# Row-filtered 3x3 convolution: two 18-row sets of four forms per image become one 28-row set of six forms

**Profiler page.** One profiled execution on the slowest core, in us unless ns is written; L12 is line 12 of the kernel. 1 busy time (PEld: TensorE's weight loads), 2 busy tenths in 40 slices (PEclk: granted clock), 3 DMA queues, 4 the chain that ended last, 5 costly groups with the idle time before them and its releaser, 6 DMA issues.

```text
span 103.9 us, 2073 instructions; the slowest of 8 cores (102.9 to 103.9 us)
## 1 busy us (share of the span) xinstructions
PE 88.4 (85%) x654; PEld 63.4 (61%) x654; DVE 78.2 (75%) x117; ACT 74.3 (71%) x100; POOL 54.0 (52%) x40
## 2 busy tenths in 40 slices
PE   0009876599999999999998999999999999899960
PEld 0009752378866668857884777488748865648550
DVE  4683974988999778976799399858894951992980
ACT  2346474787999598799898989998889519906160
POOL 5220293039999369206922399298026998133500
PEclk9999999769999999999999999999999999999999
DMA  1979999998120304015001700340034000420165
GB/s 23 279 155 294 327 319 322 333 328 286 47 110 0 117 0 199 0 75 235 0 0 37 276 5 3 157 159 0 0 149 163 0 0 6 199 110 0 65 255 188
DMA packets 3898, 13.56 MB, mean 131 GB/s; under 512 B 432, under 2 KB 1072, under 8 KB 3504
## 3 DMA queue, kind: packets, MB, share of 16 engines
q1 hardware_dynamic: 3888, 13.44, 38.4%
HBM read 7.01 MB, written 6.42 MB: 129 GB/s over the span
## 4 chain that ended last, share of the span: by engine, by line
PE 59%; DVE 9%; issue 8%; DMA 8%; POOL 6%; ACT 6%; SPq 1%; DVEq 0%; ACTq 0%; POOLq 0%
PE rows L873 27%; PE rows L926 15%; PE mid L911 15%; DMA xt<-in_x 8%; POOL pairs L393 3%; DVE stats L706 2%; DVE prest L658 2%; POOL pairs L390 2%; ACT phead L514 2%; PE mid L811 1%; DVE pairs L651 1%; ACT unused L451 1%; ACT rows L499 1%; ACT xn L488 1%; DVE wclip L729 1%
## 5 line engine op out<-in xcount | busy, mean ns | idle before, releaser
L873 PE MATMUL rows<-head,wT 128*128 128x280 f16 (+2 forms) x144 | 36.5, 291 | 2.1 <-DVE rest L759 2.1
L873 PE MATMUL rows<-rest,wT 128*128 128x280 f16 (+2 forms) x144 | 36.3, 291 | 0.0
L390 POOL TENSOR_TENSOR pairs<-xt 128x1008 f32<-128x1008 f32 x8 | 20.7, 2593 | 11.1 <-DVE wclip L729 6.1
L658 DVE SCALAR_TENSOR_TENSOR prest<-pairs,scale,phead 128x2016 f16<-128x2016 f32 x8 | 22.8, 2849 | 3.4 <-ACT phead L514 3.4
L926 PE MATMUL rows<-phead,wF 128*128 128x280 f16 (+1 forms) x96 | 21.6, 272 | 0.0
L926 PE MATMUL rows<-prest,wF 128*128 128x280 f16 (+1 forms) x96 | 21.6, 272 | 0.0
L911 PE MATMUL mid<-phead,wF 128*128 128x504 f16 x48 | 18.1, 377 | 0.8 <-issue 0.5
L873 PEld LDWEIGHTS rows<-head,wT 128*128 128x128 f16 x144 | 14.6, 101 | 6.8 <-issue 2.8
L911 PE MATMUL mid<-prest,wF 128*128 128x504 f16 x48 | 18.1, 377 | 0.0
L514 ACT ACTIVATE phead<-pairs,scale 128x2016 f16<-128x2016 f32 x8 | 15.8, 1974 | 3.0 <-POOL pairs L393 2.5
L318 POOL TENSOR_TENSOR rest<-xn,head 128x616 f16<-128x616 f32 x6 | 8.0, 1328 | 18.1 <-ACT xn L488 18.1
(11 more groups left out here) (99 smaller groups left out, 113.9 us busy)
## 6 DMA issues: line engine op xcount, KB each, us to landing
xt<-in_x SPq DMA_DIRECT2D x3, 1568.0 KB, 18.4
out<-xt SPq DMA_DIRECT2D x7, 504.0 KB, 2.9
out<-xt SPq DMA_DIRECT2D x7, 280.0 KB, 2.2
xt<-in_x SPq DMA_DIRECT2D x2, 392.0 KB, 9.1
xt<-in_x SPq DMA_DIRECT2D x1, 588.0 KB, 7.8
out<-xt SPq DMA_DIRECT2D x2, 252.0 KB, 2.7
packed<-in_weights SPq DMA_DIRECT2D x1, 290.0 KB, 4.1
packed<-in_weights SPq DMA_DIRECT2D x1, 288.0 KB, 4.1
```

The source lines that it names most:

```text
L390: gp.tensor_tensor(pairs[:, k % RING, 0:SROWS, :].rearrange("p r w -> p (r w)"), xt[:, i, (lo - 1) * W:(hi - 1) * W], xt[:, i, (lo + 1) * ...
L658: dve.scalar_tensor_tensor(words(prest, u), pairs[:, k % RING, :, :], scale[:, i, :], words(phead, u), ALU.mult, ALU.subtract).then_inc(pr ...
L873: ins = pe.matmul(rows[u % 2][:, b, 0:r1 * W - r0 * W], wT[:, tap, :], part[:, e % 2, r0 + dy:r1 + dy, dx:dx + W], start=(tap == 0 and par ...
```

**Starting point.**

| | before |
|---|---|
| time, median of 3 runs | 104.84 us (104.74 to 114.71) |
| time of the profiled execution | 105.45 us |
| its span on the slowest core | 103.9 us |
| TensorE matmuls (PE) busy | 88.4 us, 654 matmuls |
| VectorE (DVE) busy | 78.2 us |
| ScalarE (ACT) busy | 74.3 us |
| GpSimd (POOL) busy | 54.0 us |
| share of PE in the chain that ended last | 59% |

**Computes.**

```python
def _gn(v, G=32, eps=1e-05):
    g = v.reshape(B_, G, C_ // G, H_, W_)
    m = jnp.mean(g, axis=(2, 3, 4), keepdims=True)
    s = jnp.var(g, axis=(2, 3, 4), keepdims=True)
    return ((g - m) / jnp.sqrt(s + eps)).reshape(v.shape)

def _L0_conv_ref(x, w, gamma, beta, mean, var):
    fact = gamma * jax.lax.rsqrt(var + EPS)
    ws = w * fact[:, None, None, None]
    delta = jnp.max(jnp.abs(ws), axis=(1, 2, 3), keepdims=True) / QMAX
    wq = _quant_ste(ws, delta)              # round to 8-bit steps of delta
    y = conv(x, wq, 3x3, padding 1)
    bias_q = round((beta - mean * fact) / delta) * delta
    y = y + bias_q[None, :, None, None]
    return jnp.where(y >= 0, y, SLOPE * y)

x = x + _L0_conv_ref(_gn(x), w, gamma, beta, mean, var)   # x: 32 x 128 x 56 x 56, f32
```

**Modification.** Each image now has edges of 14 rows and one set of 28 rows, in 7 groups of four rows (`QUADS`). A set takes six forms, each a combination of row steps (`steps`, row r+1 minus row r-1) with its own combined filter (`FORM_TAPS`); four output rows are recovered from the six products with the factors 1, 2, 4 and 8. Forms 1 to 4 share one PSUM bank each and are used once per image (`evict`, `odd`, `even`, the four shares), forms 5 and 6 are added by `join`. VectorE takes the row steps of images 1 to 3 (GpSimd those of image 0), builds all forms and their rests, and combines the products, reading at most one operand of each combination from PSUM. GpSimd keeps the rests of the edges after image 0 and adds the set's branch to the input for images 0 and 1. The edges go piece by piece (7 rows, 392 columns) through two banks, and the lists of all engines are written out anew. The scale that lifts the f16 words (`LIFT`) goes from 256 to 64.

```diff
-LIFT = 256.0
+LIFT = 64.0
...
-FORMS = 4
-PAIRS = 9
-SROWS = 2 * PAIRS
-SETS = 2
-RING = 4
-POOL_SETS = (5, 6)
+QUADS = 7
+SROWS = 4 * QUADS
+FORMS = 6
+TIMES = 24.0
+TOP, BOTTOM = 0, 1
+FORM_TAPS = ((-4.0, -4.0, -4.0), (-4.0, 4.0, -4.0), (1.0, 2.0, 4.0), (1.0, -2.0, 4.0), (6.0, 0.0, 0.0), (0.0, 0.0, 24.0))
+FORM_BANK = (0, 2, 1, 3, 4, 5)
+EDGE_BANKS = (6, 7)
+MEAN_BANK, SQUARE_BANK = 4, 5
 def conv_block(nc, x, weights, out):
@@ -47,86 +52,38 @@
...
+            eng.tensor_tensor(steps[:, i % RING, :, :].rearrange("p r w -> p (r w)"), xt[:, i, (LO + 1) * W:(HI + 1) * W],
+                              xt[:, i, (LO - 1) * W:(HI - 1) * W], ALU.subtract).then_inc(steps_ok[i], 1)
...
+            take_steps(gp, 0)
...
+            group_scale(1)
+            subtract_head(gp, 1, TOP)
+            group_scale(2)
+            subtract_head(gp, 1, BOTTOM)
+            subtract_head(gp, 2, TOP)
+            subtract_head(gp, 2, BOTTOM)
+            group_scale(3)
+            add_set(gp, 0, 0)
+            add_set(gp, 0, 1)
+            add_set(gp, 1, 0)
+            subtract_head(gp, 3, TOP)
+            add_set(gp, 1, 1)
+            subtract_head(gp, 3, BOTTOM)
...
+            def evict(i):
+                act.wait_ge(form_done[0], i + 1)
+                act.wait_ge(form_done[1], i + 1)
+                if i:
+                    act.wait_ge(plus_ok, 2 * i)
+                    act.wait_ge(minus_ok, 2 * i)
+                act.activation(first[:, :, :], ps[:, 0:2, 0:NF], ACT.Copy).then_inc(first_ok, 1)
+            def bend(i):
+                y = branch[:, i % RING, :]
+                act.wait_ge(joined, i + 1)
+                act.wait_ge(share_ok, 3 * (i + 1))
+                act.activation(y, y, ACT.Prelu, bias=ybias[:, :], scale=fscale[:, :], alpha=SLOPE).then_inc(bent, 1)
...
+            sums(1)
+            filters(2)
+            edge_head(0, BOTTOM)
+            affine(0, 0)
+            form_head(0, 1)
+            form_head(0, 0)
+            centres(1)
+            affine(0, 1)
+            squares(1)
+            affine(0, 2)
+            sums(2)
+            variance(1)
+            form_head(0, 2)
+            group_shift(1)
+            centres(2)
+            edge_head(1, TOP)
+            evict(0)
+            normalise(1, TOP)
+            form_head(1, 0)
+            squares(2)
+            affine(0, 3)
+            normalise(1, BOTTOM)
+            form_head(1, 1)
+            edge_head(1, BOTTOM)
+            affine(1, 0)
+            variance(2)
+            sums(3)
+            group_shift(2)
+            affine(1, 1)
+            form_head(1, 2)
+            edge_head(2, TOP)
+            centres(3)
+            normalise(2, TOP)
+            form_head(2, 0)
+            evict(1)
+            affine(1, 2)
+            normalise(2, BOTTOM)
+            form_head(2, 2)
...
+            def lower(i):
+                dve.wait_ge(steps_ok[i], 1)
+                if i:
+                    dve.wait_ge(form_ok[0], 2 * i)
+                dve.scalar_tensor_tensor(low[:, :, :, :], quad_inputs(i)[:, :, 1:3, :], -3.0, quad_steps(i)[:, :, 1:3, :],
+                                         ALU.mult, ALU.add).then_inc(low_ok, 1)
...
+                dve.scalar_tensor_tensor(form[:, 0:QUADS, :], low[:, :, 1, :], centre6[:, i, :], low[:, :, 0, :], ALU.add,
+                                         ALU.add).then_inc(form_ok[0], 1)
...
+                dve.tensor_tensor(form[:, QUADS:2 * QUADS, :], low[:, :, 1, :], low[:, :, 0, :],
+                                  ALU.subtract).then_inc(form_ok[0], 1)
...
+                dve.scalar_tensor_tensor(form[:, slot * QUADS:(slot + 1) * QUADS, :], by_quad[:, :, 1, :], times, by_quad[:, :, 2, :],
+                                         ALU.mult, ALU.add).then_inc(form_ok[1], 1)
...
+                dve.scalar_tensor_tensor(form[:, form_rows(2), :].rearrange("p (q s) w -> p q s w", s=2), by_quad[:, :, 0:2, :], -4.0,
+                                         by_quad[:, :, 2:4, :], ALU.mult, ALU.add).then_inc(form_ok[2], 1)
...
+                dve.scalar_tensor_tensor(form_words(frest, i, j), form[:, form_rows(j), :], scale[:, i, :], form_words(fhead, i, j),
+                                         ALU.mult, ALU.subtract).then_inc(frest_ok[j], 1)
...
+                dve.tensor_tensor(minus[:, :], first[:, 0, :], ps[:, 2, 0:NF], ALU.subtract).then_inc(minus_ok, 1)
+                dve.tensor_tensor(ps[:, 1, 0:NF], first[:, 1, :], ps[:, 3, 0:NF], ALU.subtract).then_inc(minus_ok, 1)
...
+                dve.tensor_tensor(plus[:, :], ps[:, 2, 0:NF], first[:, 0, :], ALU.add).then_inc(plus_ok, 1)
+                dve.tensor_tensor(ps[:, 3, 0:NF], ps[:, 3, 0:NF], first[:, 1, :], ALU.add).then_inc(plus_ok, 1)
...
+                dve.tensor_tensor(ends[:, 0, :, :], by_row(ps[:, 3, 0:NF]), by_row(plus[:, :]), ALU.add).then_inc(end_ok, 1)
...
+                dve.scalar_tensor_tensor(quad_outputs(i)[:, :, 1, :], by_row(ps[:, 1, 0:NF]), 2.0, by_row(minus[:, :]), ALU.mult, ALU.add).then_inc(share_ok, 1)
...
+                dve.scalar_tensor_tensor(quad_outputs(i)[:, :, 2, :], by_row(ps[:, 3, 0:NF]), 4.0, by_row(plus[:, :]), ALU.mult, ALU.add).then_inc(share_ok, 1)
...
+                dve.scalar_tensor_tensor(ends[:, 1, :, :], by_row(ps[:, 1, 0:NF]), 8.0, by_row(minus[:, :]), ALU.mult, ALU.add).then_inc(share_ok, 1)
...
+                dve.tensor_tensor(quad_outputs(i)[:, :, 0:4:3, :].rearrange("p q m w -> p m q w"),
+                                  ps[:, 4:6, 0:NF].rearrange("p m (q w) -> p m q w", w=W), ends[:, :, :, :],
+                                  ALU.add).then_inc(joined, 1)
...
+            take_steps(dve, 1)
+            forms_ends(0)
+            form_three(1)
+            lower(1)
+            form_four(1)
+            form_one(1)
+            add_direct(0, 2)
+            form_two(1)
+            take_steps(dve, 2)
+            form_rest(0, 2)
+            lower(2)
+            odd(0)
+            even(0)
+            share_second(0)
+            form_rest(1, 0)
+            share_third(0)
+            share_last(0)
+            share_first(0)
+            form_one(2)
+            add_direct(0, 3)
+            join(0)
+            form_two(2)
+            form_rest(1, 1)
+            forms_ends(1)
+            add_direct(1, 0)
+            take_steps(dve, 3)
+            add_direct(1, 1)
+            form_rest(1, 2)
+            lower(3)
+            forms_ends(2)
+            form_three(2)
+            form_rest(2, 0)
+            odd(1)
+            add_direct(1, 2)
+            share_second(1)
...
+            def forms(i, j):
+                if i == 0 and j == 0:
+                    pe.wait_ge(wF_ok, 3)
+                pe.wait_ge(fhead_ok[j], i + 1)
+                pe.wait_ge(frest_ok[j], i + 1)
+                if i and j < 2:
+                    pe.wait_ge(first_ok, i)
+                    pe.wait_ge(end_ok, i)
+                    pe.wait_ge(share_ok, 3 * i)
+                if j == 2:
+                    if i:
+                        pe.wait_ge(joined, i)
+                    if i + 1 < B:
+                        pe.wait_ge(gvar_ok, i + 2)
+                    means_read = min(i + 2, B - 1)
+                    pe.wait_ge(small_ok, means_read)
+                    pe.wait_ge(centre_ok, 2 * (means_read + 1))
+                for slot in (2 * j, 2 * j + 1):
+                    to = ps[:, FORM_BANK[slot], 0:NF]
...
+                        for part in (fhead, frest):
+                            ins = pe.matmul(to, wF[:, dx, slot, :], part[:, i % RING, slot_rows(slot), dx:dx + W],
+                                            start=(dx == 0 and part is fhead), stop=(dx == 2 and part is frest))
+                ins.then_inc(form_done[j], 1)
...
+            direct(0, 0)
+            direct(0, 1)
+            mean(1)
+            direct(0, 2)
+            direct(0, 3)
+            mean_square(1)
+            forms(0, 0)
+            mean(2)
+            forms(0, 1)
+            forms(0, 2)
+            direct(1, 0)
+            forms(1, 0)
+            mean_square(2)
+            direct(1, 1)
+            forms(1, 1)
+            mean(3)
+            direct(1, 2)
+            forms(1, 2)
+            direct(1, 3)
+            direct(2, 0)
+            forms(2, 0)
+            mean_square(3)
+            direct(2, 1)
+            forms(2, 1)
+            direct(2, 2)
+            forms(2, 2)
+            direct(2, 3)
+            forms(3, 0)
+            forms(3, 1)
+            direct(3, 0)
+            forms(3, 2)
+            direct(3, 1)
+            direct(3, 2)
+            direct(3, 3)
+            direct(3, 4)
```

More of the change, by code:

```diff
@@ L65, in conv_block, with piece_rows, piece_no, piece_bank @@
     VECTORS = 4
-    PARTS = 1
-    assert C == P and EB * W <= BANK and PAIRS * W <= BANK and EDGE % BANKS == 0
-    assert 2 * EDGE + SETS * SROWS == H and sum(LOADS) == CHUNKS and CROWS * W <= BANK
```

(247 more changed lines are left out.)

564 lines of the change are left out of this document (197 added, 367 removed).

**Forecast.** Behind its start the kernel was taken as bound by TensorE, so matmul columns decide: 104.8 - 4.0 + 0.3 + 1.3 of waits, about 102.4 us, 8 times in 10 between 100.4 and 105.0.

**Effect.** The edit cost 1.9% of the run time.

The changed kernel takes 106.87 us (106.78 to 107.15, 4 runs), the kernel before in the same runs 105.08 us. The ratio is 1.0187, with a 95% interval of 1.0131 to 1.0243: slower by 1.9%, where 102.4 us were forecast. The span of the profiled execution is 105.2 us, 103.9 us before.

A forecast was written before the change was run, and what follows sets the result against it.

The forecast's parts named there:

- the edges and sets take TensorE 4.0 us less: TensorE's edge and set matmuls: 288 in the edges and 144 in the sets take 73 us instead of 77.0.
- the turn from image 0 to image 1: Near 38 to 43 us: TensorE waits 1 to 3 us for GpSimd's first edge rest, behind ScalarE's long list.
- The 0.3 us put in for a longer way to the first matmul: At the start: eight input rows instead of six and three larger VectorE operations add about 0.3 us.
- The step that failed: After the first turn: VectorE and ScalarE, about 16 and 15 us per 18 us image, leave little room; direct pieces give time.
- the slow first 36 matmuls: At TensorE's start: the first 36 matmuls stay 1.7 us slower than the next 36.
- The way named for a slower result: VectorE needs over 18.5 us an image, TensorE waits in every turn, time near 107 us; chance of slower 0.10.

**Why the prediction was wrong.**

The main cause: VectorE's form operations of image 3 and GpSimd's additions for images 0 and 1 fell together at 66 to 73 us, both on data in SBUF alone, and GpSimd held VectorE off. Three VectorE operations took 2.2 us instead of 0.55 us, 5.0 us in all; VectorE had no gap from 56 to 74 us, so TensorE waited 2.4 us for it near 80 us, and on three of eight cores (four of eight in a second profile) the clock fell behind this wait, another 1.7 us. With the same additions at full size held back from 66 to 75 us (and a branch buffer for each image, which this needs), until VectorE read from PSUM, the kernel took 0.985 of the time before; unchanged, it took 1.0187. The difference, 3.4% or 3.5 us, is more than the whole loss of 1.9%.

Point by point:

- The forecast that the edges and sets take TensorE 4.0 us less was right: on cores at full clock they fell from 80.5 to 76.3 us. Direct pieces of 18 matmuls of 392 columns took 3.02 to 3.05 us and pairs of forms 2.02 to 2.06 us, as sized at 168 ns a matmul. Without the collision at 66 to 73 us the kernel became faster than before by 1.5%, where the forecast of 102.4 us meant 2.3%.
- The forecast named the turn from image 0 to image 1 as the weak place, with 1 to 3 us, and put 1.3 us into the sum. It came: 1.3 us for the edge rest that GpSimd makes in 1.74 us. Beside it stood two waits that were not sized: 0.8 us because the third direct piece needs the bank of the first, whose addition VectorE's list places behind the forms of image 0, and 0.5 us for a form rest. With these 1.3 us more the sum would be 103.7 us, 1.1 us less than before; the kernel with the additions held back gained 1.5%, 1.6 us.
- The 0.3 us put in for a longer way to the first matmul did not appear in these traces: the first direct piece began at 19.15 us on the slowest core, 19.42 before.
- The step that failed is that "the VectorE and ScalarE loads, about 16 and 15 us in the 18 us of an image, leave little room, but the direct pieces stand between a set's products and the next use of its banks": it puts the waits after the first turn at nothing. It has no term for what an operation costs beside another engine. In 18 us near the middle VectorE was in fact busy 16.92 us and ScalarE 17.66. Of VectorE's 16.92 us, 2.7 us went to two operations being held up by GpSimd's edge rests: a form operation of 2.10 us instead of 0.55, and a rest of 2.17 us instead of 1.02. With so little room, what an operation costs beside another engine decides, and GpSimd's list was never laid beside VectorE's. TensorE's wait of 2.4 us in front of the forms of image 3 was missing from the sum.
- A second missing term is the clock. The mean granted clock was 0.59 to 0.61 for the 4 us behind that wait on three cores (0.50, the 1.2 GHz level, for 3 of the 4 us), and 1.00 on five cores with the same wait. With 36 small matmuls in the wait, no core lost the clock there, and the ratio fell from 1.0187 to 1.0015. The time is that of the slowest of eight cores, so one is enough.
- The forecast kept 1.7 us for the slow first 36 matmuls. That loss is absent in the changed kernel, whose first 36 take 6.05 us at full clock. It brought little: in the kernel before five cores had it and three had not, and their spans were alike, 102.9 to 103.9 and 103.1 to 103.7 us. On the three, what TensorE won at its start it waited for again: on core 1 the chain leaves TensorE at 28.0 us for ScalarE's statistics and comes back at 31.6.
- The way named for a slower result, "VectorE's small combinations through PSUM and its f16 rests cost more than sized", with 107 us, came near the time for another reason. The combinations took 0.56 us each throughout, and a rest of 784 elements 1.02 us undisturbed. VectorE's list was not too long: with the additions on it (5.0 us) and none on GpSimd, the kernel took 0.9832 of the time before.

The trace of the kernel before already held the sign. These are two of its GpSimd differences of 1008 and two of 504 elements (start us, us):

```profile
26.55 4.34 POOL L390 TENSOR_TENSOR pairs<-xt 128x1008 f32<-128x1008 f32 x1
30.85 3.28 POOL L393 TENSOR_TENSOR pairs<-xt 128x504 f32<-128x504 f32 x1
...
38.59 2.33 POOL L390 TENSOR_TENSOR pairs<-xt 128x1008 f32<-128x1008 f32 x1
40.88 1.26 POOL L393 TENSOR_TENSOR pairs<-xt 128x504 f32<-128x504 f32 x1
```

and VectorE's rests of a set in the same kernel, equal in size:

```profile
25.40 3.31 DVE L658 SCALAR_TENSOR_TENSOR prest<-pairs,scale,phead 128x2016 f16<-128x2016 f32 x1
...
29.28 3.73 DVE L658 SCALAR_TENSOR_TENSOR prest<-pairs,scale,phead 128x2016 f16<-128x2016 f32 x1
...
41.96 2.31 DVE L658 SCALAR_TENSOR_TENSOR prest<-pairs,scale,phead 128x2016 f16<-128x2016 f32 x1
```

Equal operations differ by 1.0 to 2.0 us, and the long ones of both engines stand at the same time, 25 to 34 us; the means of the groups hid this. Before, VectorE was busy 78.2 of 103.9 us; the new kernel, with 85.1 of 105.2 us, had no gap where it mattered.

The Trainium skill, "SBUF — State Buffer", section "Who interferes with whom", says that a VectorE instruction with two SBUF inputs contends with a GpSimd instruction that reads SBUF, that the port pair the two engines share is an exclusive lock, and that, outside the two-port performance modes, a VectorE instruction with at most one SBUF input does not contend. The traces agree: 2.2 instead of 0.55 us for forms, which ended at 68.5, 70.7 and 72.8 us while three additions ran one after another from 66.3 to 72.4 us, and 0.55 to 0.57 us for combinations with one operand in PSUM beside the same additions, in the kernel that held these back.

What stays open: why some cores lose the clock behind the wait and others do not; they all waited 2.42 us. Open too is the start: in the profile with the additions held back the slowest core began its first direct piece at 20.84 us and not at 19.15; no run tells the reason or the price.

**What to carry to other kernels.**

When work moves between VectorE and GpSimd, lay their lists beside each other in time, and price an operation with both inputs in SBUF by what GpSimd runs then: look for equal operations with different durations, not at the group's mean. Place GpSimd's long operations beside VectorE operations that read PSUM; here one wait on GpSimd, with a branch buffer for each image, did that and turned 1.0187 into 0.985. When deferring work out of a collision, look at its stores as well: the additions at the very end of the list removed TensorE's wait but left the time at 1.0012, because the late stores lengthened the tail to 5.0 us.

**What the runs showed of the hardware.**

- GpSimd and VectorE alternated by whole instructions when both worked on SBUF alone: three additions of 2.03 us let three form operations through, one behind each. A GpSimd rest of 840 elements beside VectorE's row steps took 3.38 us, and 1.73 us where VectorE read PSUM, so the delay goes both ways.
- A wait of TensorE of 2.4 us was followed by a granted clock of 0.59 to 0.61 over 4 us on three of eight cores, and by slow matmuls on four of eight in a second profile. A wait of 1.3 us at 40 us was followed by it on no core; where this wait was 2.3 to 2.4 us, on seven cores of six profiles, it was followed by a lower clock once. In the kernel before, a wait of 2.1 to 2.2 us in front of the first direct matmuls was followed by the lower clock on five of eight cores. The price of one fall was 1.7 us of TensorE's time (5.86 against 4.20 us for the 24 matmuls behind it).
